# Feature map of the second self attention: affine part and centring folded into the weights, power on GpSimd, new order of a turn

### What does this kernel compute?

```python
def _feature_map(x, gamma, beta):          # _layer_norm over the 16 elements of a head, eps 1e-5
    return _layer_norm(x * gamma + beta)
q = (hidden_states @ Wq.T).reshape(b, t, H, D)      # H = 16 heads, D = 16
k = (hidden_states @ Wk.T).reshape(b, t, H, D)
v = (hidden_states @ Wv.T).reshape(b, t, H, D)
q = _feature_map(q, gamma, beta)
k = _feature_map(k, gamma, beta)
q = q * D ** (-0.5)
attn = jnp.einsum('bqhd,bkhd->bhqk', q, k) ** 2
attn = jnp.where(mask, attn, 0.0)                   # mask: causal
o = jnp.einsum('bhqk,bkhd->bqhd', attn, v)
z = jnp.sum(attn, axis=-1)
o = o / (jnp.swapaxes(z, 1, 2)[..., None] + EPS)
return o.reshape(b, t, H * D) @ Wo.T                # then residual and layer norm
```

### Which lines change?

- The weights of q and k are rewritten once in SBUF: each column is scaled by gamma, and the mean over each head's 16 columns is subtracted; beta is centred too. This is done in six steps, one at the end of VectorE's list in each of the first six turns of the first layer's cross attention.
- The feature map loses its gain pass, its sum and its centring pass; it keeps the addition of (centred) beta, the square, the sum of squares and the multiplication.
- The square root on ScalarE and the reciprocal on VectorE give way to one power (-0.5) of 32 columns on GpSimd.
- The walk knows a fifth batch, `far` (two ahead): its tokens are transposed at the end of the turn, v of `after` is computed later in the turn, and VectorE does the whole feature map before it masks the scores of `now`. ScalarE squares the second half of the scores of `before` first.

```diff
@@ -419,10 +420,10 @@
 
                 def batch(n):
                     return seq[n] if 0 <= n < len(seq) else None
-                for n in range(-1, len(seq) + 2):
+                for n in range(-2, len(seq) + 2):
                     if n == len(seq) and name == "moe1" and early is not None:
                         early()
-                    turn(batch(n), batch(n - 1), batch(n + 1), batch(n - 2))
+                    turn(batch(n), batch(n - 1), batch(n + 1), batch(n - 2), batch(n + 2))
                 m = MOES[name]
                 if name == "moe1" and readout is not None:
                     readout()
@@ -490,7 +491,9 @@
                     pool.tensor_tensor(rstd8[:, 4 * h:4 * h + 4], bve8[:, 4 * h:4 * h + 4], neghalf[:, 0:4],
                                        ALU.pow).then_inc(sems["bpw"], 1)
 
-            def turn(now, before, after, old):
+            def turn(now, before, after, old, far):
+                if after and after[0] is ATTN1:
+                    power(*after, "fm_e", "fm_p", fms[:, 3, :], fms[:, 2, :], 2 * NH)
                 if after and after[0] is MLA0:
                     a0(*after)
                 if after and after[0] is XATTN0:
@@ -640,11 +643,6 @@
                 wait(act, ph, "fm_c", i, 1)
                 act.activation(fm2[:, :, :], fm1[:, :, :], ACT.Square).then_inc(sems["fm_q"], 1)
 
-            def map_root(ph, i):
-
-                wait(act, ph, "fm_e", i, 1)
-                act.activation(fms[:, 3, :], fms[:, 2, :], ACT.Sqrt).then_inc(sems["fm_p"], 1)
-
             def o_t(ph, i):
 
                 wait(act, ph, "ot_ps", i, 1)
@@ -710,34 +708,31 @@
                     hidden_high(half, u)
 
                 blocks(act, m, splitter(m), unit)
-                if name == "moe0":
-                    load_table(ACT.Sqrt, 1)
-
-            def maps(now, before, after):
-
-                if after:
-                    x_t(*after)
+
+            def maps(now, before, after, far):
+
+                if before:
+                    weigh(*before, 1)
                 if now:
                     y(*now)
-                if before:
-                    weigh(*before, 1)
                 if before and not now:
                     first_group()
+                if after:
+                    map_square(*after)
                 if before:
                     outputs(*before)
                 if after:
                     values(*after)
-                    map_square(*after)
                 if before:
                     o_t(*before)
+                if far:
+                    x_t(*far)
                 if now:
                     weigh(*now, 0)
-                if after:
-                    map_root(*after)
-
-            def turn(now, before, after, old):
-                if ATTN1 in [t_[0] for t_ in (now, before, after) if t_]:
-                    maps(now, before, after)
+
+            def turn(now, before, after, old, far):
+                if ATTN1 in [t_[0] for t_ in (now, before, after, far) if t_]:
+                    maps(now, before, after, far)
@@ -899,23 +894,11 @@
                     return
                 src = T[0][:, :].rearrange("p (h d) -> p h d", d=HD)
 
-                def g(c_):
-                    return R["gb"][:, c_ * HD:c_ * HD + HD].unsqueeze(1).to_broadcast([P, 2 * NH, HD])
-
-                def per_head(k):
-                    return fms[:, k, :].unsqueeze(2).to_broadcast([P, 2 * NH, HD])
                 if part == 0:
                     wait(dve, ph, "qk_ps", i, 1)
                     wait(dve, ph, "fm_q", i)
                     wait(dve, ph, "yt_ps", i)
-                    dve.tensor_tensor(fm1[:, :, :], src, g(0), ALU.mult).then_inc(sems["fm_g"], 1)
-                    wait(dve, ph, "fm_g", i, 1)
-                    dve.tensor_tensor(fm2[:, :, :], fm1[:, :, :], g(1), ALU.add).then_inc(sems["fm_b"], 1)
-                    wait(dve, ph, "fm_b", i, 1)
-                    dve.tensor_reduce(fms[:, 0, :], fm2[:, :, :], AX_X, ALU.add).then_inc(sems["fm_s"], 1)
-                    wait(dve, ph, "fm_s", i, 1)
-                    dve.scalar_tensor_tensor(fm1[:, :, :], in0=per_head(0), scalar=-1.0 / HD, in1=fm2[:, :, :],
-                                             op0=ALU.mult, op1=ALU.add).then_inc(sems["fm_c"], 1)
+                    dve.tensor_tensor(fm1[:, :, :], src, per_dim(1), ALU.add).then_inc(sems["fm_c"], 1)
                 if part == 1:
                     wait(dve, ph, "fm_q", i, 1)
                     dve.tensor_reduce(fms[:, 1, :], fm2[:, :, :], AX_X, ALU.add).then_inc(sems["fm_v"], 1)
@@ -923,9 +906,34 @@
                     dve.tensor_scalar(fms[:, 2, :], fms[:, 1, :], 1.0 / HD, EPS, ALU.mult, ALU.add).then_inc(sems["fm_e"], 1)
                 if part == 2:
                     wait(dve, ph, "fm_p", i, 1)
-                    dve.reciprocal(fms[:, 0, :], fms[:, 3, :]).then_inc(sems["fm_r"], 1)
-                    wait(dve, ph, "fm_r", i, 1)
-                    dve.tensor_tensor(fm1[:, :, :], fm1[:, :, :], per_head(0), ALU.mult).then_inc(sems["fm_y"], 1)
+                    dve.tensor_tensor(fm1[:, :, :], fm1[:, :, :], per_head(3), ALU.mult).then_inc(sems["fm_y"], 1)
+
+            def per_dim(c_):
+                return R["gb"][:, c_ * HD:c_ * HD + HD].unsqueeze(1).to_broadcast([P, 2 * NH, HD])
+
+            def per_head(k):
+                return fms[:, k, :].unsqueeze(2).to_broadcast([P, 2 * NH, HD])
+
+            def centred(step):
+
+                k = step // 3
+                w = W["w1_qk"][:, 512 * k:512 * k + 512].rearrange("p (h d) -> p h d", d=HD)
+                if step == 0:
+                    dve.wait_ge(s_row, 16 * len(ROWS))
+                    dve.wait_ge(s_w["e"], NW["e"])
+                    dve.tensor_reduce(rec[:, 0:1], R["gb"][:, HD:2 * HD], AX_X, ALU.add).then_inc(s_beta, 1)
+                    dve.wait_ge(s_beta, 1)
+                    dve.scalar_tensor_tensor(R["gb"][:, HD:2 * HD], in0=rec[:, 0:1].to_broadcast([P, HD]), scalar=-1.0 / HD,
+                                             in1=R["gb"][:, HD:2 * HD], op0=ALU.mult, op1=ALU.add).then_inc(s_beta, 1)
+                if step % 3 == 0:
+                    dve.tensor_tensor(fm1[:, :, :], w, per_dim(0), ALU.mult).then_inc(s_gain, 1)
+                if step % 3 == 1:
+                    dve.wait_ge(s_gain, k + 1)
+                    dve.tensor_reduce(fms[:, 0, :], fm1[:, :, :], AX_X, ALU.add).then_inc(s_sum, 1)
+                if step % 3 == 2:
+                    dve.wait_ge(s_sum, k + 1)
+                    dve.scalar_tensor_tensor(w, in0=per_head(0), scalar=-1.0 / HD, in1=fm1[:, :, :],
+                                             op0=ALU.mult, op1=ALU.add).then_inc(s_fold, 1)
 
             def rule(ph):
                 if ph is RULE0:
@@ -1163,20 +1171,22 @@
                     dve.tensor_reduce(VALID[:, :], MK[:, :, :], AX_X, ALU.max)
                     dve.tensor_scalar(MKN[:, :, :], MK[:, :, :], -NEG, NEG, ALU.mult, ALU.add).then_inc(s_mk2, 1)
 
-            def turn(now, before, after, old):
-                if old and "x_out" in old[0].fires:
+            def turn(now, before, after, old, far):
+                if not (after and after[0] is ATTN1) and old and "x_out" in old[0].fires:
                     x_out(*old)
-                if ATTN1 in [t_[0] for t_ in (now, before, after) if t_]:
+                if ATTN1 in [t_[0] for t_ in (now, before, after, far) if t_]:
                     if after:
                         feature_map(*after, 0)
+                    if after and old:
+                        x_out(*old)
+                    if after:
+                        feature_map(*after, 1)
                     if before:
                         divided(*before)
+                    if after:
+                        feature_map(*after, 2)
                     if now:
                         masked(*now, 0)
-                    if after:
-                        feature_map(*after, 1)
-                        feature_map(*after, 2)
-                    if now:
                         masked(*now, 1)
                     if before:
                         d2(*before)
@@ -1200,6 +1210,8 @@
                     logits(*router(old))
                 if after and after[0] is XATTN0:
                     reference_features(*after)
+                if now and now[0] is XATTN0 and now[1] < 3 * KC:
+                    centred(now[1])
 
             def maximum(g):
                 wait(dve, XATTN1, "s_ps", g, 1)
@@ -1392,15 +1404,20 @@
                 src = rT[:, KC:2 * KC, :] if ph is XATTN0 else xT[:, :, :]
                 over_k(M[:, 256:512], lambda k: src[:, k, :], lambda k: v[:, k, :]).then_inc(sems["v_ps"], 1)
 
-            def qkv(ph, i):
+            def qk(ph, i):
 
                 if i == 0:
                     pe.wait_ge(s_w["e"], NW["e"])
-                w, v = wv("w1_qk"), wv("w1_v")
+                    pe.wait_ge(s_fold, KC)
+                w = wv("w1_qk")
```

(33 more changed lines are left out.)

### What does the profiler show before the change?

The page is one execution under the profiler, slowest core; times in us unless marked ns, Lnnn a source line. Parts: engine busy times, 40 slices in busy tenths (PEclk is TensorE's granted clock), DMA queues, the critical chain, the costliest instruction groups (busy, mean ns, idle before and its releaser), DMA issues.

```text
span 830.7 us, 16597 instructions
## 1 busy us (share of the span) xinstructions
PE 730.0 (88%) x6115; PEld 592.6 (71%) x6116; DVE 532.1 (64%) x1067; ACT 330.5 (40%) x627; POOL 46.8 (6%) x94
## 2 busy tenths in 40 slices
PE   6999999988889879995778686679999999999995
PEld 5777778867677657883445355468888888888884
DVE  2455465555555557778587746567777777777776
ACT  2444545553435334332344434234333433334331
POOL 0000011110111120000000001000000000000000
PEclk9999999999999999998899769889999999999998
DMA  8400000000000004221000000153333434343431
GB/s 299 147 2 2 2 2 2 3 1 2 2 2 2 1 1 135 88 70 38 1 2 1 1 1 0 31 128 103 111 110 100 121 90 131 88 122 99 115 87 51
DMA packets 19794, 47.61 MB, mean 57 GB/s; under 512 B 3029, under 2 KB 7253, under 8 KB 19742
## 3 DMA queue, kind: packets, MB, share of 16 engines
q1 hardware_dynamic: 19742, 46.89, 19.3%
HBM read 45.53 MB, written 1.35 MB: 56 GB/s over the span
## 4 chain that ended last, share of the span: by engine, by line
PE 73%; DVE 15%; issue 5%; ACT 4%; POOL 2%; DMA 1%; SPq 0%; DVEq 0%; ACTq 0%; POOLq 0%
PE S L1280 24%; PE T L1280 24%; PE OB L1280 11%; PE M L1280 9%; DVE mxp L1003 2%; PE OB L1473 1%; DVE SM L993 1%; ACT PT L625 1%; POOL rstd L455 1%; PE OB L1482 1%; DVE X L1142 1%; PE T L1411 1%; PE S L1439 1%; DVE bst L1149 1%; PE M L1303 1%
## 5 line engine op out<-in xcount | busy, mean ns | idle before, releaser
L1280 PE MATMUL S<-blkl,hidh 128*128 128x256 f32 x328 | 93.8, 286 | 10.9 <-DVE hidl L1130 10.9
L703 ACT ACTIVATE hidh<-PT 128x512 fp32r<-128x512 f32 x82 | 51.9, 633 | 119.8 <-DVE PT L1125 119.8
L1280 PE MATMUL S<-blkh,hidh 128*128 128x256 f32 x328 | 93.3, 284 | 0.0
L1280 PE MATMUL S<-blkh,hidl 128*128 128x256 f32 x328 | 93.2, 284 | 0.0
L709 ACT ACTIVATE SM<-T 128x512 f32<-128x512 f32 x82 | 49.1, 599 | 100.2 <-PE T L1280 100.2
L1280 PEld LDWEIGHTS S<-blkl,hidh 128*128 128x128 f32 x328 | 62.9, 192 | 15.5 <-ACT hidh L703 12.1
L1003 DVE TENSOR_REDUCE mxp<-S 128x8 f32<-128x1024 f32 x48 | 56.5, 1218 | 23.6 <-PE S L1280 23.6
L1114 DVE SCALAR_TENSOR_TENSOR SM<-M,PR 128x512 f32<-128x512 f32 x40 | 27.7, 691 | 64.2 <-PE T L1280 52.0
L1280 PEld LDWEIGHTS S<-blkh,hidh 128*128 128x128 f32 x328 | 63.3, 193 | 3.5
L1280 PE MATMUL T<-HTh,blkl 128*128 128x512 f32 x164 | 65.6, 400 | 0.0
L1280 PE MATMUL T<-HTh,blkh 128*128 128x512 f32 x164 | 65.6, 400 | 0.0
(11 more groups left out here) (255 smaller groups left out, 1506.8 us busy)
## 6 DMA issues: line engine op xcount, KB each, us to landing
PR<-route_w SPq DMA_DIRECT2D x66, 256.0 KB, 3.8
blk<-in_blocks SPq DMA_DIRECT2D x41, 384.0 KB, 4.2
PR<-route_w SPq DMA_DIRECT2D x7, 512.0 KB, 4.0
CTXT<-in_ctxT SPq DMA_DIRECT2D x1, 1024.0 KB, 9.4
CTX<-in_ctx SPq DMA_DIRECT2D x1, 1024.0 KB, 11.2
out<-X SPq DMA_DIRECT2D x4, 256.0 KB, 2.2
X<-in_x SPq DMA_DIRECT2D x1, 768.0 KB, 7.1
w_qk<-in_w_qk SPq DMA_DIRECT2D x2, 256.0 KB, 4.1
```

What stands on the lines that cost most here:

```text
L703: act.activation(hidh[half][:, :], hidm[half][:, :], ACT.Copy).then_inc(s_hh, 1)
L1280: return pe.matmul(out_, lhsT, rhs, start=start, stop=stop, **kw)
```

### How long did it take before?

| | us |
|---|---|
| median of 3 runs | 831.51 |
| profiled execution's own time | 832.76 |
| its span | 830.7 |
| span: TensorE busy | 730.0 (88%) |
| span: VectorE busy | 532.1 (64%) |
| span: ScalarE busy | 330.5 (40%) |
| span: GpSimd busy | 46.8 (6%) |
| one 11 us stretch of the stage, 422 to 433 us: TensorE, VectorE, ScalarE, GpSimd busy | 8.32, 9.06, 5.98, 0.56 |
| the stretch after it, 433 to 444 us | 8.11, 8.81, 5.02, 0.55 |
| square of the map on ScalarE, 128x512 (L641) | 0.63 |
| gain, beta, sum and centring on VectorE, each 128x512 (L911, L913, L915, L917) | 0.69 each |
| layer-norm statistics of a batch on VectorE (L1072, L1036, L1039, L1041) | 0.42, 0.43, 0.18, 0.15 |

### Faster or slower?

The edit cost 1.3% of the run time.

The change makes the kernel slower: 842.47 us (median of 4 runs, 840.39 to 843.24) against 832.17 us for the kernel before on the same chip, a ratio of 1.0128 with the 95% interval [1.0087, 1.0168]. The profiled execution has a span of 840.3 us against 830.7 us.

What follows compares the result with a forecast made beforehand. The prediction took the stage as bound by the loop of a turn, not by TensorE or VectorE alone. It summed 831.5 + 8 (seven turns) + 2 (first map) + 1 (folding) to 842 us, range 822 to 850.

Steps and rivals of the forecast that it cites:

- the loop of a turn: Map end, TensorE's transposes, next q and k, VectorE's next map between two masks; from 11.3 us to about 12.5 us.
- The price of the power: GpSimd's new power in each turn: 0.15 us per further column, carried on to 5.3 us at 32 columns.
- The first map: First map of the stage, where nothing hides the power: 2 us more.
- the fold: Folding the weights: six passes of about 0.7 us in the cross attention, partly in VectorE's idle time, 1 us.
- the tail: Time behind the stage's last map: no term in the forecast sum, left at zero.
- the 2.6 us of passes: Work removed from the first map, 2.6 us, set against the 5.3 us of the power.
- The way to the other side: Power mostly fixed, about 1.5 us for 32 columns: loop some 9.3 us, kernel 817 us; chance of faster 0.27.
- TensorE's 8.3 us: TensorE's work in a turn, 8.3 us, which with its waits would set a loop of some 9.3 us.
- The break-even: Length of the power in the turn at which the change neither gains nor loses: about 3.9 us.

### Why was the prediction right?

**The main cause.** The prediction said some 842 us, slower, because a power of 32 columns would stand in the loop of a turn. It is so: the kernel is slower because a power of 32 columns on GpSimd takes 5.43 us and stands in the loop of every turn of the second self attention. With ScalarE's root (0.23 us) and VectorE's reciprocal (0.35 us) put back in its place and all else of the change kept, the kernel took 802.39 us instead of 842.47 us, a ratio of 0.9675 to the kernel before. The rest of the change is a large gain, and the power spends all of it and 10 us more.

**The price of the power.** The prediction carried the line through 1 column (0.56 us) and 4 columns (1.01 us) on to 32, eight times beyond the last measured width, and had 5.3 us; the trace shows 5.43 us. Seven widths from 1 to 32 columns, tried in one run, lie on one line of 0.40 us and 0.157 us a column. (One of the six other powers of 4 columns takes 1.38 us in every trace; the rest take 1.01 or 1.02 us.) The Trainium skill, page "GPSIMD Engine Reference", section "3.1 Elementwise — side-by-side cycle accounting", gives GpSimd about 2.6 cycles an element where VectorE needs about 1, for an addition. The trace agrees in direction for an addition of 256 columns: 0.73 us on GpSimd, 0.42 us on VectorE, a ratio of 1.7 with the fixed part of each in it. It shows that a power is of another kind: 31 more columns cost 4.87 us.

**The loop.** The prediction summed two masks, the square of the scores, the copies of k and q, the map's square, sum and scaling, the power and the multiplication to 12.5 us a turn, against 11.3 us before, and measured were 12.54 us against 11.34 us. In two of the seven turns the chain went this way, and they took 12.07 us each. In the other five, of 12.3 to 13.2 us, the chain went from the map over TensorE's transposes and the next q and k, 3.7 to 4.5 us at a lower granted clock, to the next map. The prediction told of that way for the kernel before, but left it out of the sum for the kernel after, and said that the masks behind the power were part of the cost. They are hardly: with both masks moved ahead of the map's end, under the power, the turn was 12.47 us. The two ways are nearly equally long, and both hold the power. The power in the loop was foreseen; that the mean of the turns came out at the sum is in part luck, since the way that was summed took 12.1 us and the way that was left out 12.7 us on average.

**The first map, the fold, the tail.** The first map ends 2.2 us later (2 predicted). Counted from the start of the stage it is 2.7 us, just the 5.3 us of the power less the 2.6 us of passes that the prediction named and rounded down. The six passes over the weights, put at 1 us, cost nothing that can be seen: VectorE's busy time grew by 4.1 us between 95 and 185 us, and the stage began 0.5 us earlier; but two other kernels with the same passes began it 2 to 3 us later than the kernel before, so a cost of 1 us could not be told from the spread. Behind the last map 1.2 us came back, which the prediction had left at zero; TensorE's granted clock there is 0.74 instead of 0.60. The sum, 842 us, came out at 842.47 us because these errors are small and of either sign; that it fits to half a us is luck.

**The way to the other side.** The prediction held that with a power of 1.5 us the turn would be 9.3 us, set by TensorE's 8.3 us, and the kernel at 817 us. The mechanism exists, but the floor is lower: at a power of 1.65 us the turn took 8.3 us, and with root and reciprocal 8.1 us. The 8.3 us of TensorE were read from a stretch of 11 us at a granted clock of 1.00 that is not one turn: it holds 88 products, a turn holds 72. The turn of the kernel before from 427.5 to 438.1 us, at 1.00, has 7.70 us of TensorE. The break-even was put at a power of 3.9 us, and with powers of 24 and 16 columns (4.16 us: a turn of 11.88 us; 2.91 us: 9.55 us) the turns enclose the 11.34 us of the kernel before.

**What the parts are worth.** The folded weights alone took the kernel from 831.0 to 827.0 us (ratio 0.9928 [0.9892, 0.9964]). The new order on top of them, with the root kept, took it to 802.4 us, 25 us less. By the chains of waits, the end of a map with the fold alone waits for TensorE's transposes, q, k, v and scores one behind the other, then for a mask, the squaring of scores and the root; with the new order the transposes, q, k and v are out of the chain. The middle turns, at full clock in both kernels, get shorter by 2.2 us on average, and two turns that had run at a lower granted clock by 3.9 and 4.7 us. The power on top of both adds 40 us: 4.4 us in the first map, 31.1 us in the seven turns, and the rest behind the last map. Of this rest about 3 us lie in the experts of the second layer, where nothing was changed. Their length in the profiled executions is 285.6 us in two kernels, the one with fold, order and root and the one with the masks under the power, and 288.5 us in all others, with and without the power. What sets it stays open. I count these 3 us neither to the power, which leaves it some 37 us, nor to the order, which leaves it some 22 us.

### What carries over to other kernels?

Cost an operation on an engine by its price per column as well as by its fixed part before moving it: here two measured widths of the same power, 1 and 4 columns, were enough to forecast that of 32. In a loop that hands a tile from engine to engine, ask how long the tile itself is under way; the idle share of the engine that takes the work over (6% busy) says nothing of that. A bundle that comes out slower can hold a good part: measure it with the suspect alone taken back.

### What did the runs show of the hardware that was not expected?

- A shorter wait of TensorE paid more than its own length. In the loop with the power TensorE waits 2.5 to 2.9 us for each map from the third turn on, and the granted clock of the stretches of turns is 1.00 in some and 0.82 to 0.86 in others; the four products of q and k took 1.88 us in the turn from 422 us (full clock, 2.4 GHz) and 3.62 us in that from 410 us (much of it at the half clock, 1.2 GHz, after an idle time of 5.5 us ahead of its transposes). In the kernel with root and reciprocal, where TensorE works 7.7 of 8.1 us, all turns from the second on have 1.00. So taking 4.8 us out of the power's place went together with less busy time of TensorE per turn, 7.7 us instead of up to 10.0 us for the same instructions. From 24 to 16 columns, too, the power lost 1.25 us and the turn 2.3 us, as the granted clock rose from 0.75 to 1.00. The Trainium skill, page "TensorE: Matmul & The Clock Gate", section "HAM oscillation — how this bites in real kernels", describes the same pattern, idle gaps after which the work starts at the lower clock; in this trace it is visible in some turns and not in others with nearly the same gap (2.81 us ahead of a turn at full clock, 2.88 us ahead of one at 0.86), and no run here shows what decides between them.
- The order in which VectorE and ScalarE take their short instructions was worth more than five times what the removed work brought: 22 to 25 us, against 4 us for three passes of 0.69 us in each of 8 turns.
